# Symmetric squarings with one turned quarter, strided LSTM columns copied by GpSimd, and the output grouped by four nodes

**Trace summary.** One profiled execution on the slowest core, in us unless ns is written; L12 is line 12 of the kernel. 1 busy time (PEld: TensorE's weight loads), 2 busy tenths in 40 slices (PEclk: granted clock), 3 DMA queues, 4 the chain that ended last, 5 costly groups with the idle time before them and its releaser, 6 DMA issues.

```text
span 624.9 us, 14072 instructions; the slowest of 8 cores (619.0 to 624.9 us)
## 1 busy us (share of the span) xinstructions
PE 567.3 (91%) x4462; PEld 453.7 (73%) x4462; DVE 408.7 (65%) x1694; ACT 435.5 (70%) x1196; POOL 229.3 (37%) x451
## 2 busy tenths in 40 slices
PE   4999799889999999999999999999974897999993
PEld 3899788667777777877877877877753345976882
DVE  5521534788889889889889889778754344544435
ACT  1433376888988888989989989989841943547552
POOL 1212443274474374364364364454243004020001
PEclk9989999999999999999999999999997798899987
DMA  8930000011011011011011011000000000000001
GB/s 259 323 96 1 2 2 2 3 35 35 2 36 35 3 35 36 2 36 36 2 36 35 2 35 36 2 2 2 1 2 1 0 1 1 1 0 1 1 2 34
DMA packets 14008, 18.28 MB, mean 29 GB/s; under 512 B 880, under 2 KB 10864, under 8 KB 13296
## 3 DMA queue, kind: packets, MB, share of 16 engines
q1 hardware_dynamic: 13936, 17.40, 9.0%
HBM read 16.87 MB, written 0.52 MB: 28 GB/s over the span
## 4 chain that ended last, share of the span: by engine, by line
PE 61%; DVE 6%; issue 3%; POOL 3%; ACT 2%; POOLq 0%; DVEq 0%; ACTq 0%
PE bank L1115 7%; PE bank L932 7%; PE bank L887 6%; PE bank L1022 5%; PE bank L923 4%; PE bank L1006 4%; PE bank L982 4%; PE bank L993 4%; PE bank L952 3%; PE bank L874 3%; PE bank L879 3%; PE bank L964 2%; PE bank L947 2%; PE bank L909 2%; PE bank L910 2%
## 5 line engine op out<-in xcount | busy, mean ns | idle before, releaser
L659 ACT ACTIVATE Ex<-bank,nmax 128x256 f32<-128x256 f32 x256 | 118.9, 477 | 43.3 <-DVE nmax L1317 43.3
L1317 DVE CUSTOM_DVE_ANT_0 bank<-bank,MaskBias 128x256 f32<-128x256 f32 x256 | 100.8, 450 | 19.9 <-PE bank L923 19.8
L515 POOL TENSOR_TENSOR ve<-mv,eps 128x2 f32<-128x2 f32 x104 | 22.3, 214 | 161.9 <-DVE mv L1271 161.5
L516 POOL TENSOR_TENSOR rs<-ve,nhalf 128x2 f32<-128x2 f32 x104 | 72.7, 699 | 8.2
L932 PE MATMUL bank<-ident,Ex 128*128 128x128 f32 x512 | 72.6, 275 | 1.7 <-ACT Ex L659 1.3
L672 ACT ACTIVATE PTs<-bank 128x512 f32<-128x512 f32 x128 | 66.6, 627 | 0.7 <-POOL Hall L503 0.7
L932 PEld LDWEIGHTS bank<-ident,Ex 128*128 128x128 f32 x512 | 58.6, 141 | 6.7 <-ACT Ex L659 5.2
L659 ACT ACTIVATION_READ_ACCUMULATOR Ex<-bank,nmax 128x1 f32 x256 | 53.5, 209 | 0.0
L1268 DVE BATCH_NORM_STATS2 bn<-bank 128x6 f32<-128x128 f32 x144 | 35.4, 288 | 21.5 <-PE bank L964 9.3
L503 POOL TENSOR_TENSOR Hall<-rows,Yt 128x512 f32<-128x512 f32 x16 | 20.9, 1308 | 58.9 <-ACT Yt L609 58.9
L923 PE MATMUL bank<-QK 32*128 32x256 f32 x512 | 36.7, 398 | 5.6 <-ACT PTs L672 5.2
(11 more groups left out here) (241 smaller groups left out, 1399.1 us busy)
## 6 DMA issues: line engine op xcount, KB each, us to landing
Tring<-in_xT SPq DMA_DIRECT2D x16, 256.0 KB, 2.8
Xring<-in_x SPq DMA_DIRECT2D x16, 256.0 KB, 3.3
Hall<-in_xT SPq DMA_DIRECT2D x1, 2048.0 KB, 17.5
weights<-in_weights SPq DMA_DIRECT2D x1, 1152.0 KB, 10.2
Hall<-in_xT SPq DMA_DIRECT2D x1, 1024.0 KB, 11.9
Wih<-in_L_gnn_WihT SPq DMA_DIRECT2D x1, 1024.0 KB, 20.1
Whh<-in_L_gnn_WhhT SPq DMA_DIRECT2D x1, 1024.0 KB, 22.7
Hall<-in_xT SPq DMA_DIRECT2D x1, 768.0 KB, 8.0
```

Of the source, the lines that this page charges most:

```text
L516: return g.tensor_tensor(out_, tmp, nhalf[:, 0:n_], ALU.pow)
L659: e = a.activation(Ex[h][:, j, :], Hd[h][:, j * N:(j + 1) * N], ACT.Exp, scale=-1.0, bias=nmax[:, h, j:j + 1], accum_out=rsum[par][:, h, j ...
L1317: e = d.tensor_tensor_reduce(o, o, MaskBias[:, j, :], -1.0, LARGEST, ALU.add, ALU.min, nmax[:, h, j:j + 1])
```

**Starting point.**

| | before |
|---|---|
| time, median of 3 runs | 633.09 us (632.96 to 651.59) |
| time of the profiled execution | 626.74 us |
| its span, slowest core (the cores: 619.0 to 624.9) | 624.9 us |
| TensorE (PE) busy | 567.3 us, 91% |
| ScalarE (ACT) busy | 435.5 us, 70% |
| VectorE (DVE) busy | 408.7 us, 65% |
| GpSimd (POOL) busy | 229.3 us, 37% |

**Reference program.**

```python
def _L0_gnn_ref(x, L, ...):                    # L is adj
    eig = jnp.linalg.eigvalsh(L)
    lam_max = eig[-1] + 1e-08
    L_norm = 2.0 * L / lam_max - jnp.eye(N, dtype=L.dtype)
    ...
def _L1_gnn_ref(features, A, W1, b1, g1, be1, W2, b2, g2, be2):
    ...
    h = jax.nn.relu(_batchnorm(x @ W1.T + b1, g1, be1))
    out = h @ W2.T + b2
    out = _batchnorm(out, g2, be2)
def _L3_gnn_ref(x, adj, Wg0, bg0, Wg1, bg1, Wih, Whh, bih, bhh):
    h = jax.nn.relu(jnp.einsum('ts,bsh->bth', adj, x @ Wg0 + bg0))
    h = jax.nn.relu(jnp.einsum('ts,bsh->bth', adj, h @ Wg1 + bg1))
    for p in range(1, MAX_SKIP + 1):           # MAX_SKIP = 4
        nw = Tv // p
        wins = h[:, :nw * p, :].reshape(Bv * nw, p, Hd)
        last = _lstm_last(Wih[p - 1], Whh[p - 1], bih[p - 1], bhh[p - 1], wins)
        idx = jnp.arange(nw) * p + (p - 1)
        h = h.at[:, idx, :].set(last.reshape(Bv, nw, Hd))
    return h
x = _layernorm(x + _L0_gnn_ref(...)); x = _layernorm(x + _L1_gnn_ref(...))
x = _layernorm(x + _L2_gnn_ref(...)); x = _layernorm(x + _L3_gnn_ref(...))
```

**Change tried.**

- **Squarings.** Of the second half of 128 rows only the right 128 columns are computed. The missing quarter is the transpose of a quarter of the first half, made by TensorE from ScalarE's copy, in the middle of the products between two squarings; ScalarE then makes three copies in place of two.
- **LSTM.** For p = 3 and 4, and st > 0, GpSimd copies the strided columns to a contiguous tile, which TensorE reads.
- **Output.** The last LayerNorm takes the nodes in four classes (node number modulo 4). Three classes get their last value ahead of p = 4, so their transposes, residual, LayerNorm and store are put among the units of p = 4; only the fourth stays behind the last unit. The residual is written to DRAM and read back in the new order, which replaces four GpSimd copies.
- **BatchNorm.** The mean's bias is added off the chain, and the shift is one multiply-add for each column in place of a multiply and a subtraction (and, for the first BatchNorm, two more). The first chunk of 512 columns is cut in two.

```diff
+PIECES = [(0, N), (N, CH)] + [(c * CH, (c + 1) * CH) for c in range(1, NCH)]
...
+LAST = SKIP - 1
...
+CLOSED = [3, 4]
...
-def by_clock(units, halves):
+def by_clock(units, halves, after=()):
...
+        at += [(start + UNIT * u + SECOND, 2, s, f, (s,)) for u, f in after]
...
+        near = [{(p, st): sb(f"near{s}_{p}{st}", [P, SB * (N // p)]) for p in CLOSED for st in range(1, p)}
+                for s in range(STREAMS)]
+        u7 = [sb(f"u7_{s}", [P, SKIP, D]) for s in range(STREAMS)]
+        Xq = [sb(f"Xq{s}", [P, SKIP, D]) for s in range(STREAMS)]
...
+
+        def copied(p, st):
+            return sum(q - 1 for q in CLOSED if q < p) + st
...
+            for b in range(OWN):
+                sp.wait_ge(dc["x6"], b + 1)
+                sp.dma_start(kept.rearrange("b (j p) d -> b p j d", p=P)[b], x6[b][:]).then_inc(s_kept[b // SB], 16)
+            by_fours = "(s b) (m q) d -> s (b m) q d"
             for s in range(STREAMS):
-                sp.wait_ge(e_["y"], s + 1)
-                sp.dma_start(out.rearrange("(q b) (j p) d -> q p (b j) d", b=SB, p=P)[s], u7[s][:])\
-                  .then_inc(st_out, 16)
-            sp.wait_ge(st_out, 16 * STREAMS)
+                sp.wait_ge(s_kept[s], 16 * SB)
+                sp.dma_start(Xq[s][:], kept.rearrange(by_fours, b=SB, q=SKIP)[s]).then_inc(s_near[s], 16)
+            for n_, part_ in enumerate([slice(0, LAST), slice(LAST, SKIP)]):
+                for s in range(STREAMS):
+                    sp.wait_ge(e_[s]["y"], n_ + 1)
+                    sp.dma_start(out.rearrange(by_fours, b=SB, q=SKIP)[s][:, part_, :], u7[s][:, part_, :])\
+                      .then_inc(st_out, 16)
+            sp.wait_ge(st_out, 16 * 2 * STREAMS)
...
-            def n6(b):
-                g.wait_ge(dc["x6"], b + 1)
-                g.tensor_copy(X[:, b, :, :], x6[b][:]).then_inc(gc["save"], 1)
-
-            own_batches("POOL", {"zt": zt, "yt": n5, "g": gg, "n6": n6})
-
-            for s in range(STREAMS):
-                g.wait_ge(e_["st"], s + 1)
-                root(rsE[s][:], mvE[s][:, :, 1], veE[s][:], SB * J).then_inc(e_["rs"], 1)
+            own_batches("POOL", {"zt": zt, "yt": n5, "g": gg})
+
+            for p in CLOSED:
+                for st in range(1, p):
+                    for s in range(STREAMS):
+                        g.wait_ge(L_dve[s]["h"], UNITS.index((p, 0)))
+                        g.tensor_copy(shaped(near[s][p, st], p), windows(s, p, st)).then_inc(L_pool[s], 1)
+
+            for n_, part_ in enumerate([slice(0, LAST), slice(LAST, SKIP)]):
+                for s in range(STREAMS):
+                    g.wait_ge(e_[s]["st"], n_ + 1)
+                    root(rsE[s][:, part_], mvE[s][:, part_, 1], veE[s][:, part_], part_.stop - part_.start)\
+                        .then_inc(e_[s]["rs"], 1)
...
-                for m in range(J):
-                    a.wait_ge(s_sq, SQUARED[k][m])
-                    scale = inv[:, NORMALISED.index(k) + 1, 1:2] if k in NORMALISED else 1.0
-                    e = a.activation(Pw[(k + 1) % 2][:, m, :], (Sb, Pb)[k % 2][m][:, 0:N], ACT.Copy, scale=scale)
-                e.then_inc(s_sqe, 1)
+                dst, bk = Pw[(k + 1) % 2], (Sb, Pb)[k % 2]
+                scale = inv[:, NORMALISED.index(k) + 1, 1:2] if k in NORMALISED else 1.0
+                a.wait_ge(s_sq, SQUARED[k][0])
+                a.activation(dst[:, 0, :], bk[0][:, 0:N], ACT.Copy, scale=scale).then_inc(s_upper, 1)
+                a.wait_ge(s_sq, SQUARED[k][1])
+                a.activation(dst[:, 1, P:N], bk[1][:, P:N], ACT.Copy, scale=scale)
+                a.wait_ge(s_sq, SQUARED[k][2])
+                a.activation(dst[:, 1, 0:P], bk[0][:, 0:P], ACT.Copy).then_inc(s_sqe, 1)
...
-            def aff(c, par):
+            def aff(a_, z_):
 
                 for k in range(HC):
-                    x = H[k].rearrange("p (c n) -> p c n", c=NCH)[:, c, :]
+                    x = H[k][:, a_:z_]
                     e = a.activation(x, x, ACT.Relu, bias=shH[:, k, 0:1], scale=scH[:, k, 0:1])
                 e.then_inc(B_["aff"], 1)
 
-            for c in range(NCH):
-                aff(c, c % 2)
+            for a_, z_ in PIECES:
+                aff(a_, z_)
...
+            def times_adj(k, between=None, late=False):
 
                 pt.wait_ge(pre["yt"], k + 1)
                 wait(pt, pre["U"], k)
...
                     pt.wait_ge(s_read, 1)
                 for i in range(2):
                     for j in range(J):
+                        if between and i == 1 and j == late:
+                            between()
...
+                bk = (Sb, Pb)[k % 2]
                 for m in range(J):
-                    bk = (Sb, Pb)[k % 2][m]
                     for c in range(J):
-                        mm = pt.matmul(bk[:, 0:N], src[:, c, m * P:(m + 1) * P], src[:, c, :],
+                        mm = pt.matmul(bk[m][:, m * P:N], src[:, c, m * P:(m + 1) * P], src[:, c, m * P:N],
                                        start=(c == 0), stop=(c == J - 1))
                     mm.then_inc(s_sq, 1)
                 if k in NORMALISED:
...
                     total(r, Tot[:, 0:1], part[:, r, 0:1])
                 if k == 0:
                     pt.wait_ge(pre["wc"], 1)
-                multiply(*pre_turn(k))
+
+                def lower():
+
+                    pt.wait_ge(s_upper, k + 1)
+                    pt.transpose(bk[0][:, 0:P], Pw[(k + 1) % 2][:, 0, P:N], ident[:]).then_inc(s_sq, 1)
+                multiply(*pre_turn(k), between=lower, late=k in NORMALISED)
...
-                pt.wait_ge(B_["aff"], c + 1)
                 wait(pt, B_["ev"], c - 1)
-                for k in range(HC):
-                    mm = pt.matmul(bank[par][:], V2[:, k, :], H[k].rearrange("p (c n) -> p c n", c=NCH)[:, c, :],
-                                   start=(k == 0), stop=(k == HC - 1))
+                for n_, (a_, z_) in enumerate(PIECES):
+                    if a_ // CH != c:
+                        continue
+                    pt.wait_ge(B_["aff"], n_ + 1)
+                    for k in range(HC):
+                        mm = pt.matmul(bank[par][:, a_ - c * CH:z_ - c * CH], V2[:, k, :], H[k][:, a_:z_],
+                                       start=(k == 0), stop=(k == HC - 1))
...
                 if st == 0:
                     wait(pt, L_dve[s]["h"], u)
 
+                x = windows(s, p, st)
+                if p in CLOSED and st:
+                    pt.wait_ge(L_pool[s], copied(p, st))
+                    x = shaped(near[s][p, st], p)
+
                 def mm(gi, wt, rhs, start, stop):
                     return pt.matmul(shaped(bank[4 * s + gi], p), wt[:, p - 1, gi, :], rhs, start=start, stop=stop)
                 for gi, gate in enumerate("ifgo"):
                     if gate == "f" and st == 0:
                         continue
                     wait(pt, L_act[s]["g" if gate == "i" else gate], later_steps(u) if gate == "f" else u)
-                    m = mm(gi, Wih, windows(s, p, st), True, st == 0)
+                    if gate == "f" and (p, st) == (SKIP, 1):
+                        pt.wait_ge(e_[s]["u"], 1)
+                    m = mm(gi, Wih, x, True, st == 0)
                     if st == 0:
                         m.then_inc(L_pe[s], 1)
                 if st:
                     wait(pt, L_dve[s]["h"], u)
                     for gi, gate in enumerate("ifgo"):
                         mm(gi, Whh, shaped(ht[s], p), False, True).then_inc(L_pe[s], 1)
+                if (p, st) == (SKIP, 0):
+
+                    pt.wait_ge(L_act[s]["f"], later_steps(u))
+                    back(s, range(LAST))
+
+            def back(s, classes):
+
+                for q in classes:
+                    mm = pt.transpose(bank[4 * s + 1][:, q * P:(q + 1) * P], windows(s, SKIP, q), ident[:])
+                mm.then_inc(e_[s]["t"], 1)
 
             own_batches("PE", {"x": x, "zt": zt, "yt": yt, "qk": qk2, "v": v2, "s": s2, "p": p2, "pv": pv, "g": gg,
                                "u0": u0, "a0": a0, "u1": u1_, "a1": a1})
...
             for s in range(STREAMS):
                 pt.wait_ge(L_dve[s]["h"], NU)
                 pt.wait_ge(L_act[s]["f"], NF)
-                for j in range(SB * J):
-                    mm = pt.transpose(bank[4 * s + 1][:, j * P:(j + 1) * P],
-                                      windows(s, 1, 0)[:, j * P:(j + 1) * P], ident[:])
-                mm.then_inc(e_["t"], 1)
+                back(s, range(LAST, SKIP))
 
         @block.vector
         def _(d):
...
                 steps[f"S{h}"] = S(h)
             bodies("DVE", steps)
 
-            def scale_shift(sc_, sh_, mean, rs_, gname, bname, tmp, done, held_without=None):
+            def scale_shift(sc_, sh_, less_, rs_, gname, bname, n_):
                 link(d.tensor_tensor(sc_, col[gname][:], rs_, ALU.mult))
-                link(d.tensor_tensor(tmp, mean, sc_, ALU.mult))
-                if held_without:
```

(120 more changed lines are left out.)

**Estimate beforehand.** The prediction took TensorE as the busy engine in squarings and LSTM, with the end also on the critical path; gains of 3.8, 4.0, 3.4 and 1.3 us made 12.5 of 633.1, discounted to 621.5 us, range 617 to 626.

**After the run.** Change in run time: -2.5%.

On the chip of the first measurement the changed kernel takes 618.11 us, median of 4 (617.78 to 618.94), against 634.77 us, median of 4 (632.96, 633.09, 636.45 and 651.59), for the kernel before. The ratio is 0.9749, 95% interval 0.9709 to 0.9788: 2.5% faster, with 618.1 us inside the range of 617 to 626.

What follows compares the result with a forecast made beforehand.

Steps and rivals of the forecast that it cites:

- four gains of 12.5 us: Whole kernel: squarings 3.8 us, LSTM 4.0, end 3.4 and BatchNorms about 1.3, summing to 12.5 of 633.1 us.
- discount for waits and the clock: Whole kernel: some of the 12.5 us is lost to new waits and the clock, 0.9 us, giving 621.5.
- LSTM, copies: Units of p = 3 and 4: contiguous Wih columns save 0.55 us for ten units of a stream, 5.5 us.
- the period read from ScalarE's durations: LSTM units of p = 4: ScalarE's 2.08 us from gates to tanh's end holds the unit at about 2.15.
- LSTM, work put among the units: Units of p = 4: transposes, residual and statistics take back about 1.5 us, leaving an LSTM gain of 4.0.
- End: Last hidden state to last scaling: 6.3 us falls to 2.9 with one class of four per stream, gaining 3.4.
- the store: Behind the last scaling: the store stays as it is, with no gain counted.
- Squarings: Squaring stage: 0.45 us left out 15 times, a transpose of about 0.15 us added; gain about 3.8 us.
- BatchNorms: Both BatchNorm chains: three or four short operations fewer on each and a shorter first piece, together about 1.3 us.
- The rival named, half a clock in the thinned units: LSTM, p = 3 and 4: TensorE with gaps drops to 1.2 GHz, 14 us more, near 638; slower: chance 0.02.

**Why the prediction was right, and which terms were off.**

The forecast was faster by a little under 2%, from four gains of 12.5 us less a discount for waits and the clock. The direction and the range held. The size did not quite: 2.5% was measured (2.1 to 2.9), and the prediction had given the larger chance, 0.58, to a change within 2%. The main cause of the measured gain is that TensorE no longer reads Wih's moving columns with a stride in the LSTM units of p = 3 and 4: with GpSimd's copies alone the kernel before got 7.3 us faster, where the whole change brought 13.4 us on the same chip. The next are the fewer operations behind the last unit and the smaller squarings.

- **LSTM, copies: mechanism right, size too small.** The prediction gave 0.55 us for each of ten units of a stream, 5.5 us, as it let a unit of p = 4 fall from 2.7 us, the time of TensorE's products, to 2.15, where ScalarE would hold it. With the copies alone the stretch of all units fell from 54.5 to 46.7 us, 7.8 us, and the kernel got 7.3 us faster (ratio 0.988). The step that failed is the period read from ScalarE's durations: from the start of the gates to the tanh's end passed 2.08 us, which the prediction took as 2.15, but the next gates start 0.21 us after the tanh starts while its row says 0.31, so the period is 1.97. A unit of p = 4 saves 0.74 us, one of p = 3 0.66. And the first two units of p = 4 save more, 1.3 and 0.9 us on core 4; part of it, 0.5 to 0.8 us from core to core, is a stretch at a clock of 0.5 that every core of the kernel before had there and none had with the copies alone. With the copies made but not read the stretch was 54.3 us, the same as without them, against 48.4 in the changed kernel: the stride is the cause, and GpSimd's work costs nothing in these runs.
- **LSTM, work put among the units: right.** The prediction took off 1.5 us for the transposes, the residual and the statistics; measured are 1.7 (48.4 us against 46.7 with all of the output's work behind the last unit again). It costs this only because the units are short: one of them takes 2.38 us with the work and 1.97 without. With the strided reads put back TensorE holds the unit at 2.70 us, with the work and without it. There only the transposes show, of which the second stream's three take 0.36 us of TensorE's time.
- **End: right, one term left out.** From the last hidden state to the last scaling 2.72 us in place of 6.26, a gain of 3.5 where 3.4 was said. The step that missed is the store, which the prediction left as it is: from the last scaling to the end of the span it takes 2.0 us in place of 2.8, where each stream's last store is a quarter as large (with the output put back it is 2.7 again). That is 0.8 us more.
- **Squarings: right.** 3.8 us were forecast. The stage takes 51.0 us in place of 54.4 to 55.0, 3.4 to 4.0 us; with full squarings put back the kernel lost 3.4 us. The eight instructions save 0.42 us each time (1.89 to 1.47) and the transpose takes back 0.11, which would make 4.6 us in 15 squarings; a part is lost where the matrix is normalised, as TensorE waits for ScalarE's copy there (0.19 us in one such place).
- **BatchNorms: too large.** 1.3 us were forecast. The chain of the first is 0.70 us shorter (3.47 to 2.77), that of the second 0.25 (2.29 to 2.04). The first chunk cut in two brought nothing that can be seen (32.4 to 32.6 us to the next statistics), and the stage behind the second BatchNorm takes 39.4 us in place of 38.9, so that the net is about 0.3 us. In that stage the granted clock is back from 0.5 to 1.0 on most cores 9.1 us after its start in the kernels with the old BatchNorms and 10.0 us in the changed one. Over single cores the length of the stage goes with that moment, whatever the rest of the kernel: 38.6 us where the clock is back after 8.4 us, 38.9 after 9.1, 39.35 after 10.0 and 40.3 after 11.9. So the second gain went into a clock that came back later; why it came back later is not shown, as the new BatchNorm chains were not put back by themselves.
- **The sum.** The terms at full clock are 3.4 (squarings) + 0.3 (BatchNorms) + 7.8 (copies) - 1.7 (work among the units) + 3.5 (end) + 0.8 (store) = 14.1 us, where the prediction had 12.5: the copies and the store were sized too small, by 2.3 and 0.8 us, and the BatchNorms too large, by 1.0. Its discount of 0.9 us for waits and the clock had no term behind it. A second measurement of both kernels on another chip gave 13.4 us (ratio 0.978, 0.976 to 0.980), the first 15.9 (0.9749, 0.9709 to 0.9788); both intervals hold 14.1 us, 2.3%. How much of the 15.9 us is owed to the granted clock, which was 0.81 in parts of both kernels on that chip (below), stays open.
- **The rival named, half a clock in the thinned units: it did not come in the changed kernel.** The prediction priced it at 14 us, if all units of p = 3 and 4 ran at 0.5. At full clock, TensorE waits 0.33 us at most ahead of the Whh products in p = 4 and keeps a granted clock of 1.0. In the kernel before every core had 3.4 us at 0.5 near the start of p = 4, behind a gap of about 0.8 us. It cost little there, 0.5 to 0.8 us: the eight Whh instructions took 1.55 to 1.89 us in place of 1.07, but fourteen strided ones took 3.45 us on a core that ran the greater part of them at 0.5, and 3.43 on one that ran them at 1.0. With the copies in place such a stretch costs more: with only the output's work put back behind the last unit two of eight cores had it, and their units took 48.1 us in sum against 46.7. In the changed kernel the transposes fill part of the gap, but they are not shown to be what keeps the 0.5 away: with the copies alone, without these transposes, none of the eight cores had it either.
- **What the prediction did not see: 0.81.** On the first chip six of the eight cores ran from 528 us to the last unit at a granted clock of 0.81, and this stretch took about 9.5 us more on them than on the two at 1.0 (from the second BatchNorm's end to the last hidden state 97.2 us against 87.8). The metric is the slowest core, so 618.1 us holds it. On another chip the same kernel took 610.3 us, and none of its cores had 0.81. The kernel before took 633 to 636 us on the first chip and 626.7 in its profiled execution, with 0.81 for 15 to 30 us on four cores; that its other executions there had a longer one would explain them, but none of them was profiled. The Trainium skill, page "TensorE: Matmul & The Clock Gate", section "Seeing it yourself", tells of a limiter that takes a whole die to 13/16 of the clock. The number agrees, 0.81; that it takes the whole die does not, as two cores of the second die (cores 4 and 5) stayed at 1.0 while the other two had 0.81.

**What to carry to other kernels.**

When one engine is relieved, work out the new period of a pipelined loop from starts to starts on the next engine, not from the sum of durations: neighbouring instructions overlap, and here the period was 1.97 us where the durations gave 2.08 and the prediction took 2.15. Work moved under a loop costs next to nothing while another engine holds the loop and starts to cost once that engine is relieved, so two such changes have to be priced together. And read the granted clock of each core first: between two cores of one run the spans differed by 11.7 us (616.0 and 604.3), more than any single part of the change brought.

**What the runs showed of the hardware.**

TensorE's float32 products slow down with the stride of the moving columns. Four products (eight instructions) of 256 columns with a stride of two take 1.98 us against 1.89 contiguous, which is no difference to speak of; of 170 columns with a stride of three 1.98 us against 1.32; of 128 columns with a stride of four 1.98 against 1.07. The three are in the trace of the kernel before, at full clock (core 3):

```profile
573.14 1.98 PE L1115 MATMUL bank<-Hall,Wih 128*128 128x256 f32 x8
...
574.95 1.89 PE L1115 MATMUL bank<-ht,Whh 128*128 128x256 f32 x8
...
588.41 1.32 PE L1115 MATMUL bank<-ht,Whh 128*128 128x170 f32 x8
...
589.57 1.98 PE L1115 MATMUL bank<-Hall,Wih 128*128 128x170 f32 x8
...
601.59 1.07 PE L1115 MATMUL bank<-ht,Whh 128*128 128x128 f32 x8
602.50 1.98 PE L1115 MATMUL bank<-Hall,Wih 128*128 128x128 f32 x8
```

The Trainium skill, page "SBUF — State Buffer", section "Door 1: The DMA port swizzle", has lines of 16 bytes in SBUF and a penalty for each access that crosses to a new line, unless two fall into one. The trace agrees: with a stride of two float32 two columns share a line and almost nothing is lost, with a stride of four none do, and from start to start the products take twice as long (0.91 to 1.80 us). The page also says that four float32 can be strided for free; here that stride costs the factor of two, and the measurement decides.
